# Last eight ternary halves moved in between the mixings of the key stage, value stage's residual loaded in four parts, regions of the mixed activation in another order

**Profiler page.** The page is one execution under the profiler, slowest core; times in us unless marked ns, Lnnn a source line. Parts: engine busy times, 40 slices in busy tenths (PEclk is TensorE's granted clock), DMA queues, the critical chain, the costliest instruction groups (busy, mean ns, idle before and its releaser), DMA issues.

```text
span 1149.5 us, 19211 instructions; the slowest of 8 cores (1139.4 to 1149.5 us)
## 1 busy us (share of the span) xinstructions
PE 997.2 (87%) x6374; PEld 653.1 (57%) x6374; DVE 613.9 (53%) x935; ACT 426.4 (37%) x783; POOL 104.0 (9%) x209
## 2 busy tenths in 40 slices
PE   7488829999999999879999989919999998599990
PEld 4254506666666666546666656606666665366660
DVE  0779881111125444346978575132444457857987
ACT  3669762345311111012345967201111112466341
POOL 2450001000000001100021000100000000000000
PEclk9788959999999999979999999959999999699995
DMA  9862219999848978993899006977555541200213
GB/s 221 194 160 62 62 30 213 214 244 243 192 80 188 219 165 188 163 247 144 216 203 200 16 1 120 233 217 173 111 112 115 116 113 62 74 1 1 99 74 123
DMA packets 52080, 161.18 MB, mean 140 GB/s; under 512 B 5776, under 2 KB 16144, under 8 KB 51984
## 3 DMA queue, kind: packets, MB, share of 16 engines
q0 software_dynamic: 17280, 62.92, 32.3%
q1 hardware_dynamic: 31248, 80.13, 23.5%
q10 hardware_dynamic: 3456, 16.91, 4.0%
HBM read 197.56 MB, written 21.10 MB: 190 GB/s over the span
## 4 chain that ended last, share of the span: by engine, by line
PE 60%; DVE 13%; issue 9%; DMA 9%; ACT 8%; DVEq 1%; ACTq 0%; SPq 0%; POOL 0%; POOLq 0%
PE ps L552 57%; DMA ffst<-wt_ffn 4%; DVE M L843 3%; ACT aT L616 2%; ACT aT L681 2%; DMA xa<-xB 2%; DMA X<-xB 1%; PE ps L495 1%; DVE x4b L818 1%; PE ps L490 1%; DVE Xh L939 1%; DVE x4a L818 1%; ACT Xh L688 1%; DMA wts<-w_t 1%; DVE S L883 1%
## 5 line engine op out<-in xcount | busy, mean ns | idle before, releaser
L552 PE MATMUL ps<-M,wsl 128*128 128x342 bf16 (+1 forms) x2304 | 340.3, 310 | 23.1 <-DVE M L843 22.5
L552 PEld LDWEIGHTS ps<-M,wsl 128*128 128x128 bf16 x2304 | 226.2, 98 | 137.0 <-issue 27.9
L552 PE MATMUL ps<-Xh,wsl 128*128 128x342 bf16 (+1 forms) x1536 | 227.3, 311 | 27.0 <-DVE x4a L964 27.0
L552 PE MATMUL ps<-mb,wsl 128*128 128x342 bf16 (+2 forms) x1536 | 230.0, 312 | 18.7 <-DVE X L903 11.3
L552 PEld LDWEIGHTS ps<-Xh,wsl 128*128 128x128 bf16 x1536 | 150.9, 98 | 103.7 <-issue 28.2
L552 PEld LDWEIGHTS ps<-mb,wsl 128*128 128x128 bf16 x1536 | 150.7, 98 | 97.9 <-issue 20.7
L638 ACT ACTIVATE r_t<-ps 128x342 f32<-128x342 f32 (+2 forms) x96 | 43.6, 454 | 297.1 <-PE ps L552 251.0
L854 DVE TENSOR_TENSOR tmp<-ps,s_t 128x342 f32<-128x342 f32 (+1 forms) x48 | 24.6, 512 | 195.4 <-PE ps L552 191.0
L552 PE MATMUL ps<-Xh,w 128*128 128x342 bf16 (+1 forms) x768 | 114.6, 310 | 8.8 <-ACT Xh L688 8.5
L552 PEld LDWEIGHTS ps<-Xh,w 128*128 128x128 fp8e4 x768 | 75.5, 98 | 47.7 <-issue 11.5
L616 ACT ACTIVATE aT<-xa,vec,c1mug 128x342 f32<-128x342 f32 (+1 forms) x144 | 85.1, 664 | 31.5 <-DVE M L843 19.6
(11 more groups left out here) (92 smaller groups left out, 763.6 us busy)
## 6 DMA issues: line engine op xcount, KB each, us to landing
ffst<-wt_ffn SPq DMA_DIRECT2D x64, 512.0 KB, 10.8
sx<-xB SPq DMA_DIRECT2D x24, 344.0 KB, 7.7
xa<-xB SPq DMA_DIRECT2D x24, 344.0 KB, 3.5
X<-xB SPq DMA_DIRECT2D x12, 688.0 KB, 15.2
x1s<-X ACTq DMA_DIRECT2D x12, 688.0 KB, 10.5
xp<-x1s SPq DMA_DIRECT2D x48, 172.0 KB, 3.7
wsl<-wt_r POOLq DMA_DIRECT2D x16, 512.0 KB, 10.5
wsl<-wt_k POOLq DMA_DIRECT2D x16, 512.0 KB, 9.9
```

Source lines behind the costliest of these rows:

```text
L552: mm = e.matmul(bank(key)[:, lo:W], lhs[:, k, :], rhs, start=(k == 0), stop=(k == CH - 1))
```

**Old kernel.**

| what | us |
|---|---|
| median of 3 runs | 1151.24 (1151.21 to 1152.47) |
| profiled execution, its own time | 1151.1 |
| its span, slowest core (core 4) | 1149.5 |
| spans of the 8 cores | 1139.4 to 1149.5 |
| TensorE busy | 997.2 (87%) |
| VectorE busy | 613.9 (53%) |
| ScalarE busy | 426.4 (37%) |
| mean granted clock, by core | 0.932 to 0.937 |

**Reference program.**

```python
def attn_ref(x, ...):                       # d = 2048
    h = layernorm(x);  hp = shift(h)
    xr, xk, xv = (mu * h + (1 - mu) * hp for mu in (mu_r, mu_k, mu_v))
    r = sigmoid(xr @ Wr.T);  k = xk @ Wk.T;  v = xv @ Wv.T
    wkv = exp(u + k) * v / (exp(u + k) + 1e-8)
    x = x + (r * wkv) @ Wout.T
    h2 = layernorm(x);  h2p = shift(h2)
    xr2 = cmu_r * h2 + (1 - cmu_r) * h2p;  xk2 = cmu_k * h2 + (1 - cmu_k) * h2p
    return x + sigmoid(xr2 @ cWr.T) * (square(relu(xk2 @ cWk.T)) @ cWv.T)

def ffn_ref(x, weight, bias):
    scale = mean(abs(weight))
    w_t = clip(round(weight / scale), -1, 1)      # ternary
    return x @ (w_t * scale).T + bias

x = layernorm(x + attn_ref(x, ...))
x = layernorm(x + ffn_ref(x, weight, bias))
```

**Change tried.**

`tern(24)` to `tern(31)` stood behind all mixings (`lerp2`) in VectorE's program, directly ahead of the value stage's evictions. They now stand one after each second step of the mixing loops, four in the loop b = 0 and four in b = 1. Their loads use buffers 0 and 1 (ffst) instead of 2 and 3 (ffst2, which lies over the squares' scratch), and the first two are issued ahead of the loads of X. The first five loads of x1 come behind the ternary halves, which use the same memory. The residual x4 was loaded in groups of four slabs at ck slabs 11 and 12, behind the ck stage and at cr slab 2; it is now loaded at ck slab 11 and at cr slabs 1, 4 and 8. The regions of M change from k, v, r to r, v, k, and with them two waits.

```diff
-MPOS = {"k": 0, "v": 1, "r": 2}
+MPOS = {"r": 0, "v": 1, "k": 2}
...
     def tern_buffer(t):
-        return t % 4 if t < FF1 else 2 + t % 2
+        return t % 4 if t < FF1 else t % 2
...
+        tern_load(FF1)
+        tern_load(FF1 + 1)
         for b in range(3):
-            e.wait_ge(s_mm, U[("o", 8, b - 1) if b else ("k", 15, 2)] + 1)
+            e.wait_ge(s_mm, U[("o", 8, b - 1) if b else ("r", 15, 2)] + 1)
             for g in range(4):
                 e.dma_start(out=X[:, b, 4 * g + 1:4 * g + 5, :],
                             in_=xB[b, :, 4 * g:4 * g + 4, :]).then_inc(s_xo[b][g], 16)
-        for i in range(5):
-            x1_load(e, i)
-        e.wait_ge(s_st, 6)
-        tern_load(FF1)
-        tern_load(FF1 + 1)
         for t in range(FF1, 32):
             tern_store(t)
             if t + 2 < 32:
                 tern_load(t + 2)
-        for i in range(5, 48):
+        for i in range(48):
             x1_load(e, i)
...
             if w == "o" and j < 7:
-                e.wait_ge(s_mm, U[("r", 15, 2)] + 1)
+                e.wait_ge(s_mm, U[("k", 15, 2)] + 1)
...
                 for key in mix_step(b, s):
                     scaled2(*key)
-                if b == 2 and s in (11, 12):
+                if b == 2 and s == 11:
                     for bb in range(3):
-                        x4_load(bb, s - 11)
-
-        for bb in range(3):
-            x4_load(bb, 2)
+                        x4_load(bb, 0)
...
                 evict("cr", s, b)
-                if s == 2:
-                    x4_load(b, 3)
+                if s in (1, 4, 8):
+                    x4_load(b, (1, 4, 8).index(s) + 1)
...
             for s in range(4, SL):
                 for key in mix_step(b, s):
                     lerp2(*key)
+                if s < 12 and s % 2:
+                    tern(FF1 + 4 * b + (s - 5) // 2)
             for s in range(4):
                 for key in mix_step(b + 1, s):
                     lerp2(*key)
-        for t in range(FF1, 32):
-            tern(t)
```

**Outcome.**

| | before | after |
|---|---|---|
| median, us | 1151.28 (1151.21 to 1152.47) | 1134.83 (1132.81 to 1137.97) |
| span of the profiled execution, slowest core | 1149.5 (core 4) | 1131.3 (core 5) |
| spans of the 8 cores | 1139.4 to 1149.5 | 1126.4 to 1131.3 |
| mean granted clock, by core | 0.932 to 0.937 | 0.937 to 0.943 |

The account below looks back on a forecast made before the run. The prediction took TensorE to bound the kernel and summed minus 29.5 us (value stage), plus 3 (key stage) and plus 7 (o stage) to about minus 19.5. Taking a little less, it forecast 1134 us, range 1123 to 1144 us.

Parts of the forecast that it names:

- The value stage's stop goes, minus 27.0 us and 2.5 us of clock: Start of the value stage: TensorE's 27.0 us stop and about 2.5 us of lower clock should go, minus 29.5 us.
- The spread loads of x4 count for nothing: Loads of the residual x4, now spread: they come in time and add nothing to the sum.
- The key stage gives back 3 us: Key stage: eight halves delay the chain 0.3 to 0.6 us each; stops for ScalarE's evictions grow by about 3 us.
- The o stage gives back 7 us: O stage: two half-megabyte loads ahead of X and seven later slabs of o lengthen the 11.3 us stop, plus 7 us.
- sum of minus 19.5 us: Whole kernel: minus 29.5 plus 3 plus 7, about minus 19.5 us; the forecast took a little less, 1134 us.

**Why the prediction was right.**

The cause of the 16.4 us is that VectorE's last eight pieces of work on the ternary weights (the halves) no longer stand ahead of the value stage's first eviction in VectorE's program. They held TensorE for 20.5 to 27.0 us there, by core, and for nothing after the change. About 10 us of what this gave were lost again in the o stage, where two loads for the halves, put ahead of the loads of the residual X in SyncE's queue, made TensorE's stop grow from 11.3 to 21.5 us in the mean of the cores.

**The value stage's stop goes, minus 27.0 us and 2.5 us of clock: right.** The 27.0 us went on the core that was read, and no core has a stop there. That core had the longest stop of the eight; the mean was 23.0 us. From the slowest core before (core 4) to the slowest after (core 5) the three stops change by -27.0, +10.7 and -1.2 us, together -17.5, and the spans by -18.2. The clock also was as forecast: behind the old stop, where it had been granted 0.60 while TensorE was idle, 66 matmuls took 12.24 us and not the 9.6 us of full clock; in the changed kernel it stays at 1.00. That moving the halves was enough, and that the crowd of loads around them made only a part of the stop (10.5 of 23.0 us), was shown from both sides: with the halves moved and the loads of the value stage's residual x4 back in their old bursts there was no stop and the ratio was 0.9863, as with the whole change (0.9868); with x4's loads spread and the halves left in place, a stop of 12.5 us in the mean stayed and the ratio was 0.9906.

**The spread loads of x4 count for nothing: right beside the rest of the change, not alone.** Alone they are worth 0.9%, because the halves waited for their own loads (up to 19 us for one) in a stretch that x4's loads filled. The forecast did not say it, and the sum did not need it.

**The key stage gives back 3 us: wrong, it gave back 0.6 us at most.** The forecast took about 4.5 us for four mixings and one half on VectorE, against the 4.2 us of two steps, so that every half would delay ScalarE's evictions, for which TensorE waits there. In the trace of the changed kernel they follow one another in 4.17 us. The trace before shows two pairs of mixings at 1.14 us each and a half of 2.14 us from its start to its end, 4.4 us together; back to back the four mixings take 2.20 us and the half 2.05, since an operation that follows at once starts 0.08 us before the one ahead of it ends. VectorE so just keeps the pace of ScalarE, whose busy time in 20 us is 18.68 us before and after. TensorE's stops there are 6.3 and 6.0 us in the mean, and the whole stage took 111.6 and 112.2 us. The step that failed was the size of VectorE's time.

**The o stage gives back 7 us: right in kind, too small, and in effect for one reason instead of two.** It gave back 10.2 us. The megabyte ahead of X was priced at the rate of all queues together, 199 GB/s, which makes 5 us, and the other 2 us stood for a shared queue and for seven slabs of o that start three units later. The megabyte cost about 10 us: from the issue of the first load of the group to the first eviction 23.8 us passed (core 5), and 13.6 us before (core 4). SyncE took 1.4 of the 10.2 us to issue the two loads, and 8.8 passed behind that. In those 23.8 us SyncE's queue moved 2.13 MB and GpSimd's queue, which was loading the slabs of o, 2.88 MB. At its 89 GB/s the megabyte is 11.7 us, an estimate that lies nearer to the measured 10.2 than the 5 us of the whole rate. The Trainium skill says in "DMA: Bandwidth & Descriptors", under "Queues, rings and completion order", that each DMA engine takes turns between the queues that have work, and that one queue's descriptors are consumed in the order of its ring; the trace agrees, with 42% of the bytes for SyncE's queue and X delayed by what stood ahead of it. The late slabs are worth 0.8 us: with the old order of the memory regions, which lets them start earlier, the stop was 20.7 us instead of 21.5 and the ratio 0.9857. With the two loads behind X's instead, and the late slabs kept, the stop was 11.7 us and the kernel took 1125.72 us, a ratio of 0.9791.

The two errors, about 3 us too much in the key stage and 3 us too little in the o stage, cancelled, and that is luck. So is a part of the rest: the forecast of 1134 us lay 2.4 us above its own sum of minus 19.5 us, without a reason given, and 1134.83 us was measured. With all stops taken as measured on the mean core it is -23.0 + 10.2 - 0.3, and about 2 us behind the old stop, of the size of the clock's cost: 15.0 us in the mean span, and 18.2 us between the slowest cores of the two profiled executions.

**What to carry to other kernels.**

Work that is not needed for a long while should not stand in an engine's program ahead of the eviction that opens a stage, least of all work that waits for its own loads: here 16 us of VectorE's work, with 42 to 47 us of waiting for its loads on cores 5 and 4, held TensorE for 23 us in the mean, and in a stage where VectorE waited for another engine's pace the same work was nearly free (0.6 us at most). When such work is moved, look where its first loads land in their queue: half a megabyte each, not needed for 160 us, they stood ahead of the one transfer that TensorE was about to wait for, and putting them behind it was worth another 9 us (1134.83 and 1125.72 us, ratios 0.9868 and 0.9791). Here a transfer ahead in a shared queue cost nearer to its bytes over that queue's share of the rate (11.7 us, measured 10.2) than over the whole rate (5 us).

**What the runs showed of the hardware.**

Two things had not been expected. The first is the size of the share: while GpSimd's queue was busy with the slabs of o, SyncE's queue moved 2.13 MB in 23.8 us (89 GB/s), where all queues together moved 211 GB/s, and one more megabyte ahead of X delayed the first use of X by 10.2 us. The second is the clock behind the o stage's stop. The stop doubled, and the restart did not get dearer: the 224 matmuls behind it took 35.16 us after a stop of 11.3 us (core 4 before) and 34.33 us after one of 22.0 us (core 5 after), and in the mean of the eight cores 35.1 us before and 34.5 us after. The granted clock in the idle stretch was 0.62 and 0.61:

```profile
485.40:496.70 11.30, 0.02 (x1) 0.05 (x2) 0.79 (x2) 0.00 (x0) 0.00 (x0) 0.62 1.03 218
496.70:531.80 35.10, 35.10 (x225) 22.76 (x226) 19.78 (x34) 6.19 (x8) 0.00 (x0) 0.93 0.84 248
```

And the same two stretches of the kernel after:

```profile
486.00:508.00 22.00, 0.02 (x1) 0.05 (x2) 0.79 (x2) 0.00 (x0) 0.00 (x0) 0.61 1.03 219
508.00:542.30 34.30, 34.30 (x225) 22.48 (x226) 19.96 (x34) 6.19 (x8) 0.00 (x0) 0.95 0.73 235
```

At full clock 224 matmuls take 32.7 us (256 in 37.34), so the restart cost 1.8 to 2.9 us on the eight cores before and 1.3 to 2.7 us after. Between stops of 11 and of 22 us, what the longer one added was its own length.
